# Ends of three graph levels run bank by bank into the next table, with the root product made ahead

### What is the reference?

```python
def _layer(h, src, dst, e_w, w_neigh, w_root, b_root, g, b):      # first network, three levels
    msg = e_w[:, None] * h[src]
    agg = jax.ops.segment_sum(msg, dst, num_segments=N)
    sum_w = jnp.clip(jax.ops.segment_sum(e_w, dst, num_segments=N), 1.0, None)
    out = agg / sum_w[:, None]
    out = out @ w_neigh.T + h @ w_root.T + b_root
    out = jax.nn.relu(out)
    mu = jnp.mean(out, axis=-1, keepdims=True)
    var = jnp.var(out, axis=-1, keepdims=True)
    return (out - mu) * jax.lax.rsqrt(var + EPS) * g + b
...
x = _layernorm(x + first_network(x))
...
combined = jnp.concatenate([x[row], ef], axis=1)                  # second network
msg = jax.nn.relu(combined @ Wn1 + bn1) @ Wn2 + bn2
```

### What was edited?

The first table stage now makes a root product too: each bank of PSUM is multiplied by the root weight after ScalarE has copied the table's bank out, and VectorE adds the bias and keeps it in a buffer (`root_v`) over the aggregation. The end of a level and the following table stage become one block. Per bank, VectorE makes aggregate times reciprocal plus `root_v`, block by block, ScalarE applies relu, VectorE takes the mean, and ScalarE squares with an accumulated sum. After one root and reciprocal for all banks, VectorE scales each bank, TensorE transposes and multiplies it, and the bank is copied and stored by itself (7 stores instead of 1); then follows the root product for the next level. In the third level the norm's weights, the residual and the second norm run bank by bank too, and the table's bias comes from VectorE while it copies PSUM out. During the end of the second level GpSimd adds the norm's bias to the residual.

```diff
@@ first level table and the ends of the levels @@
+        lin_b = arena[:, 7680:7680 + 3 * H].rearrange("p (l f) -> p l f", l=L0)
+        root_v = arena[:, 4480:4480 + NP]
+        squares = arena[:, 0:NP].rearrange("p (b f) -> p b f", f=H)
+        hf = HF[:, :].rearrange("p (b f) -> p b f", f=H)
+
...
+        def pe_table(pe, src, ready, w, root):
+
+            def turn(k):
+                if ready:
+                    pe.wait_ge(scaled.sem, scaled.at(k + 1))
+                for b in span(k)[2]:
+                    mm = pe.transpose(accf[:, b * P:(b + 1) * P], src[:, b, :], ident[:, :])
+                mm.then_inc(turned.sem, 1)
+
+            def multiply(k, weight):
+                for b in span(k)[2]:
+                    mm = pe.matmul(accf[:, b * P:(b + 1) * P], XT[:, b * P:(b + 1) * P], weight, start=True, stop=True,
+                                   skip_group_check=True)
+                mm.then_inc(made.sem, 1)
+            turn(0)
+            for k in range(BANKS):
+                if k + 1 < BANKS:
+                    turn(k + 1)
+                pe.wait_ge(rows_ready.sem, rows_ready.at(k + 1))
+                multiply(k, w)
+            if root is not None:
+                for k in range(BANKS):
+                    pe.wait_ge(copied.sem, copied.at(k + 1))
+                    multiply(k, root)
+
+        def act_turned(act, k, scale, bias):
+            a, b, _ = span(k)
+            act.wait_ge(turned.sem, turned.at(k + 1))
+            act.activation(XT[:, a:b], accf[:, a:b], ACT.Identity, scale=scale, bias=bias).then_inc(rows_ready.sem, 1)
+
+        def act_table(act, scale, bias, copies):
+
+            for k in range(BANKS):
+                act_turned(act, k, scale, bias)
+                if copies and k > 0:
+                    act_copy(act, k - 1)
+            if copies:
+                act_copy(act, BANKS - 1)
+
+        def act_copy(act, k):
+            a, b, _ = span(k)
+            act.wait_ge(made.sem, made.at(k + 1))
+            act.activation(HF[:, a:b], accf[:, a:b], ACT.Copy).then_inc(copied.sem, 1)
+
+        def dve_add_row(dve, k, dst, row, count, mark):
+            a, b, blocks = span(k)
+            dve.wait_ge(made.sem, made.at(count))
+            inst = dve.tensor_tensor(dst[:, a:b].rearrange("p (b f) -> p b f", f=H), accf[:, a:b].rearrange("p (b f) -> p b f", f=H),
+                                     rows_of(row, len(blocks)), ALU.add)
+            if mark is not None:
+                inst.then_inc(mark.sem, 1)
+
+        def sp_table(sp):
+            whole = table.rearrange("(b p) f -> p b f", p=P)
+            for k in range(BANKS):
+                blocks = span(k)[2]
+                sp.wait_ge(copied.sem, copied.at(k + 1))
+                sp.dma_start(whole[:, blocks[0]:blocks[-1] + 1, :], hf[:, blocks[0]:blocks[-1] + 1, :]).then_inc(stored.sem, 16)
+            sp.wait_ge(stored.sem, stored.at(16 * BANKS))
+
...
+        def dve_mean(ch, dve, k, sums, mean):
+            a, b, blocks = span(k)
+            c = slice(blocks[0], blocks[-1] + 1)
+            ch(dve.tensor_reduce(red[:, 0, c], sums[:, c, :], AX.X, ALU.add))
+            dve.tensor_scalar(red[:, 2, c], red[:, 0, c], -1.0 / H, None, ALU.mult).then_inc(centred.sem, 1)
+
+        def act_squares(act, k, src, done):
+            act.wait_ge(centred.sem, centred.at(done))
+            for b in span(k)[2]:
+                inst = act.activation(squares[:, b, :], src[:, b, :], ACT.Square, bias=red[:, 2, b:b + 1], accum_out=red[:, 1, b:b + 1])
+            inst.then_inc(squared.sem, 1)
+
+        def dve_deviation(ch, dve, squares_done, n):
+            dve.wait_ge(squared.sem, squared.at(squares_done))
+            dve.tensor_scalar(red[:, 1, :], red[:, 1, :], 1.0 / H, EPS, ALU.mult, ALU.add).then_inc(varied.sem, 1)
+            dve.wait_ge(rooted.sem, rooted.at(n))
+            ch(dve.reciprocal(red[:, 1, :], red[:, 1, :]))
+
+        def act_root(act, n):
+            act.wait_ge(varied.sem, varied.at(n))
+            act.activation(red[:, 1, :], red[:, 1, :], ACT.Sqrt).then_inc(rooted.sem, 1)
+
+        def dve_scale(dve, k, src):
+            for b in span(k)[2]:
+                inst = dve.tensor_scalar(src[:, b, :], src[:, b, :], red[:, 2, b:b + 1], red[:, 1, b:b + 1], ALU.add, ALU.mult)
+            inst.then_inc(scaled.sem, 1)
+
+        def first_level_phase():
+
+            loads = [(wts[:, 0:3, :], A["L0_neigh"].rearrange("l f o -> f l o")),
+                     (wts[:, 3:6, :], A["L0_root"].rearrange("l f o -> f l o")),
+                     (bc[:, 0, :], over_nodes(A["L0_gnn_ln_w"][L0 - 1])), (bc[:, 1, :], over_nodes(A["L0_gnn_ln_b"][L0 - 1]))]
+            for l in range(L0):
+                loads += [(vecs[:, l:l + 1], col(A["L0_gnn_ln_w"][l])), (vecs[:, 3 + l:4 + l], col(A["L0_gnn_ln_b"][l])),
+                          (lin_b[:, l, :], over_nodes(A["L0_gnn_lin_root_b"][l]))]
             with nc.Block() as block:
                 @block.sync
                 def _(sp):
-                    sp.dma_start(brow[:, :], one_row(A["L0_gnn_lin_root_b"][l])).then_inc(loaded.sem, 16)
+                    load_phase_part(sp, loads)
+                    sp_table(sp)
+
+                @block.tensor
+                def _(pe):
+                    pe.wait_ge(loaded.sem, loaded.at(16 * len(loads)))
+                    pe_table(pe, Xn, False, wts[:, 0, :], wts[:, 3, :])
 
                 @block.scalar
                 def _(act):
-                    act.wait_ge(mixed.sem, mixed.at(1))
-                    act.activation(Hn[:, :, :].rearrange("p b f -> p (b f)"), HF[:, :], ACT.Relu).then_inc(evac.sem, 1)
-                    normalise_act(act, Hn[:, :, :])
+                    act_table(act, 1.0, 0.0, True)
+
+                @block.vector
+                def _(dve):
+                    dve.wait_ge(loaded.sem, loaded.at(16 * len(loads)))
+                    for k in range(BANKS):
+                        dve_add_row(dve, k, root_v, lin_b[:, 0, :], BANKS + k + 1, None)
+            loaded.base += 16 * len(loads)
+            table_made(True)
+
...
+        def level_phase(l):
+
+
+            last = l == L0 - 1
+            src = Xn if last else Hn
+            loads = [(wts[:, 0, :], A["L1_gnn_Wn1"][0:H, :]), (wts[:, 1, :], A["L1_gnn_Wn2"]),
+                     (lin_b[:, 0, :], over_nodes(A["L1_gnn_bn1"])), (lin_b[:, 1, :], over_nodes(A["L1_gnn_bn2"]))] if last else []
+            with nc.Block() as block:
+                @block.sync
+                def _(sp):
+                    load_phase_part(sp, loads)
+                    sp_table(sp)
+
+                if l == L0 - 2:
+                    @block.gpsimd
+                    def _(pool):
+
+                        for k in range(BANKS):
+                            blocks = span(k)[2]
+                            c = slice(blocks[0], blocks[-1] + 1)
+                            pool.tensor_tensor(Lx[:, c, :], Xn[:, c, :], rows_of(bc[:, 1, :], len(blocks)), ALU.add)
 
                 @block.tensor
                 def _(pe):
-
-                    pe.wait_ge(loaded.sem, loaded.at(16))
-                    pe.wait_ge(copied.sem, copied.at(1))
-                    fill_rows(pe, brow[:, :])
-                    for b in range(NB):
-                        mm = pe.matmul(accf[:, b * P:(b + 1) * P], XT[:, b * P:(b + 1) * P], wts[:, 3 + l, :], start=False,
-                                       stop=True, skip_group_check=True)
-                    mm.then_inc(made.sem, 1)
+                    if last:
+                        pe.wait_ge(loaded.sem, loaded.at(16 * len(loads)))
+                    pe_table(pe, src, True, wts[:, 0 if last else l + 1, :], None if last else wts[:, 4 + l, :])
+
+                @block.scalar
+                def _(act):
+                    for k in range(BANKS):
+                        a, b, _ = span(k)
+                        act.wait_ge(mixed.sem, mixed.at(k + 1))
+                        act.activation(flat(Hn[:, :, :])[:, a:b], flat(Hn[:, :, :])[:, a:b], ACT.Relu).then_inc(evac.sem, 1)
+                        if k > 0:
+                            act_squares(act, k - 1, Hn, k)
+                    act_squares(act, BANKS - 1, Hn, BANKS)
+                    act_root(act, 1)
+                    if last:
+                        for k in range(BANKS):
+                            act_squares(act, k, Xn, BANKS + k + 1)
+                        act_root(act, 2)
+                        act_table(act, 1.0, 0.0, False)
+                    else:
+                        act_table(act, vecs[:, l:l + 1], vecs[:, 3 + l:4 + l], True)
 
                 @block.vector
                 def _(dve):
@@ -823,32 +970,59 @@
                     if l == 0:
                         ch(dve.tensor_scalar(rsum[:, :], spare, 1.0, None, ALU.max))
                         ch(dve.reciprocal(rsum[:, :], rsum[:, :]))
-                    hf = HF[:, :].rearrange("p (b f) -> p b f", f=H)
```

(94 more changed lines are left out.)

### Where does the old version spend its time?

One profiled execution on the slowest core, in us unless ns is written; L12 is line 12 of the kernel. 1 busy time (PEld: TensorE's weight loads), 2 busy tenths in 40 slices (PEclk: granted clock), 3 DMA queues, 4 the chain that ended last, 5 costly groups with the idle time before them and its releaser, 6 DMA issues. The chain is left out here.

```text
span 6398.4 us, 74871 instructions
## 1 busy us (share of the span) xinstructions
PE 3614.9 (56%) x15969; PEld 2733.7 (43%) x15970; DVE 2361.5 (37%) x4616; ACT 842.2 (13%) x1350; POOL 3166.3 (49%) x3350
## 2 busy tenths in 40 slices
PE   3777677667757777444644236555454245555352
PEld 2777455445436775433433221244343112444251
DVE  6222332333343334111211314444593334444853
ACT  0000222222221112000100003211000023111001
POOL 1776477367715772777477330277502110777011
PEclk8555788778875556555655567666586667566675
DMA  1111344244413333121322149855443379555251
GB/s 39 52 52 48 79 116 118 73 104 116 116 50 100 105 105 113 53 53 53 115 53 53 43 130 401 312 160 161 115 126 104 97 298 398 159 160 161 63 154 32
DMA packets 599935, 773.36 MB, mean 121 GB/s; under 512 B 89210, under 2 KB 505968, under 8 KB 587032
## 3 DMA queue, kind: packets, MB, share of 16 engines
q1 hardware_dynamic: 479224, 496.09, 22.8%
q0 software_dynamic: 120608, 276.12, 16.4%
HBM read 415.84 MB, written 356.02 MB: 121 GB/s over the span
## 5 line engine op out<-in xcount | busy, mean ns | idle before, releaser
L387 POOL DMA_INDIRECT arena<-table,idx_s x3128 | 2962.9, 947 | 2154.7 <-issue 897.9
L600 PE MATMUL ps<-arena,onehot 128*128 x4160 | 1067.1, 403 | 541.9 <-POOLq L383 517.9
L600 PEld LDWEIGHTS ps<-arena,onehot 128*128 128x128 f32 x4160 | 855.7, 287 | 685.9 <-issue 685.9
L365 DVE TENSOR_TENSOR onehot<-ps,dl_s 128x512 f32<-128x512 f32 x520 | 355.4, 685 | 856.6 <-PE ps L600 816.7
L1431 PE MATMUL ps<-ident,onehot 128*128 128x128 f32 x832 | 204.5, 393 | 420.3 <-DVE onehot L365 420.2
L1442 PE MATMUL ps<-arena 128*128 x1664 | 389.5, 408 | 16.2 <-issue 16.0
L1391 DVE TENSOR_TENSOR arena<-arena,ps 128x128 f32<-128x128 f32 x832 | 183.0, 281 | 561.6 <-POOLq L383 473.6
L763 DVE SCALAR_TENSOR_TENSOR arena<-ps,vecs,arena 128x256 f32<-128x256 f32 x208 | 100.6, 484 | 745.7 <-ACT arena L742 721.4
L1442 PEld LDWEIGHTS ps<-arena 128*128 128x128 f32 x1664 | 333.8, 298 | 69.5 <-issue 69.3
L1431 PEld LDWEIGHTS ps<-ident,onehot 128*128 128x128 f32 x832 | 133.4, 196 | 477.2 <-DVE onehot L365 255.9
L1340 DVE COPY arena<-ps 128x1024 f32<-128x1024 f32 x200 | 235.7, 1219 | 250.1 <-DMA table<-arena 227.9
(11 more groups left out here) (298 smaller groups left out, 4537.5 us busy)
## 6 DMA issues: line engine op xcount, KB each, us to landing
table<-arena SPq DMA_DIRECT2D x100, 2048.0 KB
values<-arena SPq DMA_DIRECT2D x832, 64.0 KB
arena<-values SPq DMA_DIRECT2D x208, 256.0 KB
arena<-table,idx_s POOLq DMA_INDIRECT x3128
arena<-edge_times SPq DMA_DIRECT2D x208, 128.0 KB, 3.2
edge_part<-arena SPq DMA_DIRECT2D x208, 128.0 KB
table<-arena SPq DMA_DIRECT2D x50, 512.0 KB
arena<-edge_part SPq DMA_DIRECT2D x98, 256.0 KB, 2.8
```

What stands on the lines that cost most here:

```text
L365: is_dst = dve.tensor_tensor(onehot[:, 4 * q:4 * q + 4, :], iota.unsqueeze(1).to_broadcast([P, 4, P]), dl_s[:, ds(j, 4)].unsqueeze(2).to_b ...
L387: pool.indirect_dma_start(ring[:, ds(t % RING * 2 * H, width)], None, tab, bass.IndirectOffsetOnAxis(ap=idx_s[:, t:t + 1], axis=0)).then_i ...
L600: mm = pe.matmul(accf[:, ds(b, P)], o, ring[:, ds(slots[u], H)], start=False, stop=False, skip_group_check=True)
```

### What were the times without the change?

| what | value |
|---|---|
| time, median of 3 runs | 6393.52 us (6391.90 to 6398.26) |
| the profiled execution's own time, and its span | 6400.13 us, 6398.4 us |
| PE, DVE, ACT, POOL busy | 56%, 37%, 13%, 49% |
| first table: transposes start 110.56, first gather of the level 134.16 | 23.6 us |
| end of level 0 and next table: 634.32 to the first gather at 702.33 | 68.0 us |
| end of level 1 and next table: 1242.95 to the first gather at 1310.06 | 67.1 us |
| end of level 2, second norm and table of the second network: 1850.97 to the first gather at 1961.20 | 110.2 us |
| granted TensorE clock from 657.4 to 682.3 and from 682.3 to 694.2 | 0.56, 0.77 |

### What happened to the run time?

The edit saved 1.7% of the run time.

| what | before | after |
|---|---|---|
| time, median | 6394.94 us (4 runs) | 6284.55 us (6282.48 to 6286.81, 4 runs) |
| ratio, with its 95% interval | | 0.983 (0.9818 to 0.9842) |
| the profiled execution's own time, and its span | 6400.13, 6398.4 us | 6284.51, 6282.8 us |
| first table, from the first load's issue or transpose to the first gather | 23.6 us | 27.3 us |
| end of level 0 to the first gather | 68.0 us | 37.1 us |

The change saves 110.4 us by the medians. The stretches give 30.9 + 29.0 + 54.1 us less, 3.7 us more for the first table and 1.7 us more in the aggregations: the first gather of the second network starts 108.8 us earlier. The two profiled executions differ by 6.8 us more behind that point, in code of which the change touches only the place one bias row is read from; the medians (110.4 us) don't show that part, and nothing is read from it.

The account below looks back on a forecast made before the run. No engine but a serial chain, with GpSimd issuing no gather between aggregations, was taken as the bound. Terms: 25.5 + 25.5 + 50 - 6 = 95 us less, so 6298 us; forecast 6300 us, range 6278 to 6326 us.

Parts of the forecast that it names:

- the aggregations stay as they are: Between the level ends: the gathers pace the aggregation, so all time saved at the level ends lies on the path.
- Levels 0 and 1 were put at 42 us each: End of level to first gather in levels 0 and 1: 42 us, 25 to 26 us less for each.
- The part up to the first scaling: Levels 0 and 1: block operations 7 us, means about 6, relu and squares behind on ScalarE: 15; deviation, table load, reciprocal 3.
- The table was put at 14 us: Levels 0 and 1: scaling overlaps transposes and products; TensorE needs about 11 us at the higher clock, so about 14 us.
- The term that was too large: Levels 0 and 1, after the table: root product 6 us, up to 13 at 1.2 GHz, hides the store; with exit 10 us.
- Level 2 was put at 60 us: End of level 2: 15, 3, 19, 2, 16 and 5 us, together 60 us, 50 us less.
- The fused norm with the second mean: Level 2, after the first deviation: two block operations per block and a second mean, 19 us, then a root, 2 us.
- the small last store: Level 2, after the table: its last small store and the block's exit take 5 us.
- The first table was to grow by 6 us: First table: three more loads and a root product longer than the store it stands behind, 6 us more.
- The second half of this step: First table: the root product is longer than the store it stands behind; part of the 6 us more, no separate size.
- The rival of the forecast: TensorE stays at 1.2 GHz, small operations cost far more, moved buffers slow gathers: about 6415 us; chance of slower 0.02.
- the 101 us of the sum: Three level ends together: 25.5 + 25.5 + 50 us less, before the first table's 6 us more.

### Why was the prediction right, and where its sizes were off?

The prediction gave 6300 us, in a range of 6278 to 6326 us; 6284.55 us were measured. It said that a serial chain, with GpSimd idle, bounds the kernel between two aggregations, that the change shortens this chain at three places, and that the aggregations stay as they are because the gathers pace them. The first two hold: the three stretches (from the end of an aggregation to the first gather of the next) lost 114.1 us. The aggregations moved by only 1.7 us of 1,582; what paces them was not tested.

The main cause of the gain is twofold, and the halves are of like size. One is that the root product and the fill with the bias row left the chain. With that part alone put into the kernel before, the three stretches became 20.1, 19.7 and 22.0 us shorter, 61.8 us together, and the kernel took 52.3 us less. Half of it or a little more was the fill: with only the fill left out of the kernel before, which then leaves the bias out of its results, the wait of VectorE for TensorE fell from 19.0, 18.8 and 18.5 to 9.0, 8.0 and 8.1 us, and the kernel took 32.8 us less. The other half is the overlap of VectorE, ScalarE and TensorE by bank. With the same instructions in the changed kernel, but each step up to the transposes waiting for all banks of the step before, the stretches were 16.1, 15.5 and 23.5 us longer, 55.2 us together, and the kernel took 6336.9 in place of 6284.6 us. Between these two kernels lie the small operations in place of large ones, the fused passes, the stores by bank and the saved stage ends, which no run takes apart: together 5.3 and 6.2 us more in levels 0 and 1, and 8.6 us less in level 2, where the norm's weights, its bias and the residual, three passes of 3.49 us, went into two operations per block and additions that GpSimd had made before. With one store for the whole table put back into the changed kernel, the three stretches were only 1.3, 1.5 and 5.0 us longer. The sum closes: 61.8 + 55.2 - 2.9 = 114.1 us.

The sum of the prediction, term by term:

- Levels 0 and 1 were put at 42 us each and took 37.1 and 38.1 us. The part up to the first scaling was put at 15 + 3 us and took 17.5 us in level 0 (15.6 up to the last square, 1.9 for deviation and root) and 18.1 in level 1. That the size came out is in part luck, since the step named the wrong engine: it added up VectorE's operations and let relu and squares run behind them, but ScalarE, busy 14.8 of 17.0 us against VectorE's 12.2, set the pace. The table was put at 14 us and took 12.9 and 13.3. The term that was too large is "the root product follows on TensorE (6 us, up to 13 at 1.2 GHz), hides the store, ... and ends in one addition and the block's exit: 10 us". From the last copied bank to the first gather it took 6.7 us at both levels. TensorE doesn't wait for that copy: the root products of the earlier banks started right behind the table's last products, 0.8 us before the last bank was copied, and the granted clock was 1.0 by then, so that the last 10 products of the table and the 50 of the root took 7.1 us. This term alone makes 6.5 us of the miss.
- Level 2 was put at 60 us and took 56.1. The fused norm with the second mean took 21.9 us where 19 + 2 were said; the table took 13.9 in place of 16 and the tail 3.4 in place of 5. With one store for the whole table this tail was 8.2 us, so the small last store was foreseen rightly, and too carefully. "DMA: Bandwidth & Descriptors" of the Trainium skill (section Anatomy of one DMA — SWDGE (gpsimd) path) gives 2.0 us plus bytes over 436 GB/s for a DMA on GpSimd's path. Carried over to these stores, which SyncE issues, that is an estimate of 2.2 us for the last bank's 64 KB and 5.8 us for the table's 1.64 MB. The traces have 2.5 us from the start of the last issue (1849.2) to the next block (1851.70), which is near it, and 7.5 us for the whole table (issued at 1852.70, next block at 1860.20), which is longer.
- The first table was to grow by 6 us, by three more loads and a root product longer than the store, and grew by 3.7. The second half of this step failed: from the last copy to the gather it took 6.9 us with the root product, against 8.3 us with the one store before, 1.4 us less. What grew is the part ahead of it, by 5.1 us: TensorE now waits for all loads before its first transpose (at 119.15), where before it transposed beside them from 110.56 on.
- The rival of the forecast, small operations much dearer than their prices and TensorE kept at 1.2 GHz, with 6415 us, for which no sum was given, was partly real but small. An operation on one block cost 0.26 to 0.28 us on VectorE, and a square with its accumulator 0.38 us. In the table behind level 0 the clock was 0.5 for the first 4.7 us of TensorE's work (8 products in 2.08 us) and full after it (1.06 us).

So the three stretches lost 13 us more than the 101 us of the sum, and the first table cost 2 us less. Against that stand the aggregations, 1.7 us longer in the profiled execution. That needs no cause: with the fill alone left out of the kernel before, which leaves the aggregations' code and buffers as they were, one of them took 543.1 in place of 540.6 us.

### What carries over to other kernels?

Where stages alternate between engines and one long stage follows, read the stretch between the long stages as a chain, and ask of every step whether its inputs were ready before the long stage began: here a product and a bias that needed nothing from the aggregation stood behind it for 19 us per level. Then cut what is left by bank and let neighbours overlap; that was worth nearly as much again (55 against 62 us), though without the overlap the small operations, even with fewer stage ends and earlier stores, cost 5 to 6 us per level. And look at how a bias gets in: filling PSUM with one bias row took 11 us of those 19. Work put behind a store was free here while it was shorter than the store (8.35 us from store to gather with the root product, 8.15 without), and early stores gained 5.0 us where nothing else stood behind them and 1.3 to 1.6 us where a root product did.

### What did the runs show of the hardware that was not expected?

GpSimd's additions held VectorE up. While they ran (7.8 us), VectorE's TENSOR_SCALAR on 4 columns, SBUF to SBUF, took 0.94 and 0.79 us in place of 0.17, while its reductions (0.68 us) and its operations with one input from PSUM and one from SBUF (0.28 us each) kept their time. Both held operations ended 0.07 us behind the start of one of GpSimd's additions (1219.33 and 1221.77), as far as GpSimd's rough records tell. With the additions moved to a block where VectorE was idle, both took 0.17 us and the part of the stretch up to the first scaling lost 1.2 us. "SBUF — State Buffer" of the Trainium skill (section Who interferes with whom) says that VectorE's tensor_scalar can take a port pair that it shares with GpSimd, whichever of the two comes second then waiting for the other's whole instruction, while on trn2 tensor_reduce, and outside the modes that use both ports an instruction with at most one SBUF input, don't contend; the trace agrees in all three.

The fill of seven banks with one bias row, 14 products of one row by 512 columns, took 11.0 us at a granted clock of 0.5, more than the whole root product (7.8, 7.6 and 7.4 us behind the fill, 8.7, 7.8 and 7.8 us without it). Without the fill the root product started on an idle TensorE and was 0.9, 0.2 and 0.5 us longer, at a mean granted clock of 0.65, 0.74 and 0.73 against 0.73, 0.76 and 0.78 behind the fill. So the fill bought the root product at most 0.9 us, for 11.
